# Shorter TensorE products and copies in a two-attention block with routed experts, and a rotary sum moved to GpSimd

## The diff under test

The bias of the second output projection is split into three bf16 rows and added by one bf16 product for both halves. The rank counts use half-precision operands. The bias of the up projection is one product of 512 columns in place of four of 128. The 32 negated maxima are transposed once instead of twice, and copied and moved as 32 rows of 128. The stack of the second attention is laid out so that the copy and the subtraction are one instruction each. Plain copies on GpSimd are written as (multiply, multiply). The rotary sum of the first attention is done by GpSimd instead of VectorE, and x1 as (add the negative mean, multiply) instead of (subtract the mean, multiply). `ORDER` is the same.

```diff
-        c_pick=np.where((q[:, None] < 3 * E) & (q[:, None] % E == np.arange(E * P // 2)[None, :] // (P // 2)), 0x3F803F80, 0
+        c_pick=np.where((q[:, None] < 3 * E * FC) & (q[:, None] % (E * FC) == np.arange(E * FC * P // 2)[None, :] // (P // 2)), 0x3F803F80, 0
...
-TILE_SHAPE = dict(c_pv="columns", f_pv="columns", d_mT="columns")
+TILE_SHAPE = dict(c_pv="columns", f_pv="columns")
...
+        out_parts = sb("out_parts", [P, D], BF16)
+        ones_bf = sb("ones_bf", [P, P], BF16)
...
-        stack2 = sb("stack2", [P, 2 * HQ, 32], F16)
+        stack2 = sb("stack2", [P, 8 * HQ + 4, HD], F16)
...
-        nm2 = sb("nm2", [P, T, NH])
-        mT2 = sb("mT2", [NH, 2, S], F16)
+        nm2 = sb("nm2", [P, P])
+        mT2 = sb("mT2", [T * NH, 2, P], F16)
...
-        hot = sb("hot", [P, T, E])
+        hot = sb("hot", [P, T, E], F16)
+        beforeh = sb("beforeh", [P, P], F16)
...
+        def stack_rows(first, slot, apart):
+
+            units = stack2[:, first:first + 2 * apart, :].rearrange("p (a u) e -> p a u e", a=2)[:, :, 0:4 * HQ, :]
+            return units.rearrange("p a (h k) e -> p a h k e", k=4)[:, :, :, slot, :]
+
+        q_rows = stack2[:, 0:4 * HQ, :].rearrange("p (h k) e -> p h (k e)", k=4)
+        k_rows = stack2[:, 4 * HQ + 1:8 * HQ + 1, :].rearrange("p (h k) e -> p h (k e)", k=4)
+        high = stack_rows(0, 0, 4 * HQ + 1)
+        high2 = stack_rows(0, 1, 4 * HQ + 2)
+        low = stack_rows(0, 2, 4 * HQ)
...
-                    sp.dma_start(up_parts[E * j:E * j + E, :], b_three[:, j, 0:E * FF // P]).then_inc(parts_in, 16)
-                    sp.dma_start(down_parts[E * j:E * j + E, :], b_three[:, j, E * FF // P:]).then_inc(parts_in, 16)
+                    sp.dma_start(up_parts[E * FC * j:E * FC * (j + 1), :], b_three[:, j, 0:E * FF // P]).then_inc(parts_in, 16)
+                    sp.dma_start(down_parts[E * FC * j:E * FC * (j + 1):FC, :], b_three[:, j, E * FF // P:]).then_inc(parts_in, 16)
...
             def d_mT(n):
                 pe.wait_ge(m_v.sem, m_v.upto(n, "nm"))
                 claim("d_mT", n)
-                for t in range(T):
-                    mm = nc.tensor.transpose(bank("d_mT", n)[0:NH, t * P:(t + 1) * P], nm2[:, t, :], eye)
-                mm.then_inc(n_t.sem, 1)
+                nc.tensor.transpose(bank("d_mT", n)[:, 0:P], nm2[:], eye).then_inc(n_t.sem, 1)
...
+                nc.tensor.matmul(out2[:, 0:T * D].rearrange("p (t d) -> p t d", t=T), ones_bf[:],
+                                 out_parts[:].rearrange("p (a d) -> p a d", a=1).broadcast_to([P, T, D]), start=True, stop=False)
                 for t in range(T):
-                    nc.tensor.matmul(out2[:, t * D:(t + 1) * D], oT2[:, t * P:(t + 1) * P], w_out2[:], start=True, stop=False)
-                    mm = nc.tensor.matmul(out2[:, t * D:(t + 1) * D], ones[0:1, :], b_out2[0:1, :], start=False, stop=True)
+                    mm = nc.tensor.matmul(out2[:, t * D:(t + 1) * D], oT2[:, t * P:(t + 1) * P], w_out2[:],
+                                          start=False, stop=(t == T - 1))
...
-                nc.tensor.matmul(out2[:, 0:T * E], before, hot[:].rearrange("p t e -> p (t e)"),
+                    pe.wait_ge(s_v.sem, s_v.upto(0, "before"))
+                nc.tensor.matmul(out2[:, 0:T * E], beforeh[:], hot[:].rearrange("p t e -> p (t e)"),
                                  start=True, stop=True)
-                nc.tensor.matmul(out2[:, T * E:2 * T * E], ones, hot[:].rearrange("p t e -> p (t e)"),
+                nc.tensor.matmul(out2[:, T * E:2 * T * E], blank[:, 0:P], hot[:].rearrange("p t e -> p (t e)"),
...
+                if s < JOINED:
+                    e = expert_of[s]
+                    nc.tensor.matmul(bank("g_up", s)[:, 0:FF], up_parts[:], pick[:, bass.ds(e * FF, FF)], start=True, stop=False)
                 for c in range(FC):
                     mm = nc.tensor.matmul(bank("g_up", s)[:, c * P:(c + 1) * P], w_up[:, s % 8, c * P:(c + 1) * P],
-                                          t_hT[:, s % 2, :], start=True, stop=s >= JOINED)
-                    if s < JOINED:
-                        e = expert_of[s]
-                        mm = nc.tensor.matmul(bank("g_up", s)[:, c * P:(c + 1) * P], up_parts[:, c * P:(c + 1) * P],
-                                              pick[:, bass.ds(e * P, P)], start=False, stop=True)
+                                          t_hT[:, s % 2, :], start=s >= JOINED, stop=s >= JOINED or c == FC - 1)
...
-                nc.scalar.copy(mT2[:, n % 2, :], bank("d_mT", n)[0:NH, 0:S]).then_inc(n_s.sem, 1)
+                nc.scalar.copy(mT2[:, n % 2, :], bank("d_mT", n)[0:T * NH, 0:P]).then_inc(n_s.sem, 1)
...
-            def a_add(n):
-                dve.wait_ge(a_v.sem, a_v.upto(n, "in"))
-                nc.vector.tensor_tensor(rot1[:], rot1[:], sw1[:], ALU.add).then_inc(a_v.sem, 1)
...
-                dve.wait_ge(a_v.sem, a_v.upto(n, "rot"))
+                dve.wait_ge(a_g.sem, a_g.upto(n, "rot"))
...
             def p_bias(n):
                 dve.wait_ge(fold_t.sem, fold_t.upto(0, "x3"))
                 nc.vector.tensor_tensor(b_out2[:], bank("p_fold3", n)[:, 0:D], b_out2[:], ALU.add).then_inc(fold_v.sem, 1)
+                dve.wait_ge(fold_v.sem, fold_v.upto(0, "sum"))
+                dve.wait_ge(s_p.sem, s_p.upto(0, "parts"))
+                nc.vector.tensor_copy(out_parts[0:1, :], b_out2[0:1, :]).then_inc(fold_v.sem, 1)
+                dve.wait_ge(fold_v.sem, fold_v.upto(0, "top"))
+                nc.vector.tensor_tensor(b_out2[0:1, :], b_out2[0:1, :], out_parts[0:1, :], ALU.subtract).then_inc(fold_v.sem, 1)
+                dve.wait_ge(fold_v.sem, fold_v.upto(0, "rest"))
+                nc.vector.tensor_copy(out_parts[32:33, :], b_out2[0:1, :]).then_inc(fold_v.sem, 1)
+                dve.wait_ge(fold_v.sem, fold_v.upto(0, "middle"))
+                nc.vector.tensor_tensor(b_out2[0:1, :], b_out2[0:1, :], out_parts[32:33, :], ALU.subtract).then_inc(fold_v.sem, 1)
+                dve.wait_ge(fold_v.sem, fold_v.upto(0, "less"))
+                nc.vector.tensor_copy(out_parts[64:65, :], b_out2[0:1, :]).then_inc(fold_v.sem, 1)
...
             def d_hi(n):
                 dve.wait_ge(d_v.sem, d_v.upto(n, "qkv1"))
                 wait(dve, d_u, n - 1, "kT")
-                q3 = qk2[:].rearrange("p (h e) -> p h e", e=HD)
-                nc.vector.tensor_copy(stack2[:, :, 0:HD], q3).then_inc(d_v.sem, 1)
+                nc.vector.tensor_copy(high, qk2[:].rearrange("p (a h e) -> p a h e", a=2, e=HD)).then_inc(d_v.sem, 1)
 
             def d_lo(n):
                 dve.wait_ge(d_v.sem, d_v.upto(n, "hi"))
-                q3 = qk2[:].rearrange("p (h e) -> p h e", e=HD)
-                nc.vector.tensor_tensor(stack2[:, 0:HQ, 2 * HD:3 * HD], q3[:, 0:HQ], stack2[:, 0:HQ, 0:HD],
-                                        ALU.subtract)
-                nc.vector.tensor_tensor(stack2[:, HQ:, HD:2 * HD], q3[:, HQ:], stack2[:, HQ:, 0:HD],
-                                        ALU.subtract).then_inc(d_v.sem, 1)
+                nc.vector.tensor_tensor(low, qk2[:].rearrange("p (a h e) -> p a h e", a=2, e=HD), high, ALU.subtract
+                                        ).then_inc(d_v.sem, 1)
...
-                nc.vector.tensor_scalar(nm2[:].rearrange("p t h -> p (t h)"),
-                                        mx2[:].rearrange("p t i g -> p (t i g)"), -1.0 / MS, -65504.0,
+                nc.vector.tensor_scalar(nm2[:, 0:T * NH].rearrange("p (h t) -> p t h", t=T),
+                                        mx2[:].rearrange("p t i g -> p t (i g)"), -1.0 / MS, -65504.0,
                                         ALU.mult, ALU.max).then_inc(m_v.sem, 1)
...
-            nc.gpsimd.memset(stack2[:, :, 3 * HD:], 0.0).then_inc(s_p.sem, 1)
+            nc.gpsimd.memset(stack2[:], 0.0).then_inc(s_p.sem, 1)
...
+            nc.gpsimd.memset(out_parts[:], 0.0).then_inc(s_p.sem, 1)
+            nc.gpsimd.memset(ones_bf[:], 1.0).then_inc(s_p.sem, 1)
...
+            def a_add(n):
+                pool.wait_ge(a_v.sem, a_v.upto(n, "in"))
+                nc.gpsimd.tensor_tensor(rot1[:], rot1[:], sw1[:], ALU.add).then_inc(a_g.sem, 1)
...
             def move(dst, src):
-                return nc.gpsimd.tensor_scalar(dst, src, 1.0, None, ALU.mult)
+                return nc.gpsimd.tensor_scalar(dst, src, 1.0, 1.0, ALU.mult, ALU.mult)
...
-                move(stack2[:, 0:HQ, HD:2 * HD], stack2[:, 0:HQ, 0:HD])
-                move(stack2[:, HQ:, 2 * HD:3 * HD], stack2[:, HQ:, 0:HD]).then_inc(d_p.sem, 1)
+                move(high2, high).then_inc(d_p.sem, 1)
...
+                nc.gpsimd.tensor_scalar(minus1[:, n % 2], mv1[:, n % 2, :, 0], -1.0, 0.0, ALU.mult, ALU.add).then_inc(c_p.sem, 1)
...
-                    last = nc.gpsimd.tensor_scalar(x1[:, n % 4, t, :], r1[:, n % 2, t, :], mv1[:, n % 2, t, 0:1],
-                                                   rl1[:, n % 2, 0, t:t + 1], ALU.subtract, ALU.mult)
```

(2 more changed lines are left out.)

## The computation

```python
# x: 16 sequences x 256 positions x 128; 16 heads of 8
# first block: attention with RMS-normed q and k, rotary embedding, tanh cap, causal mask, 4 kv heads
q = _apply_rope(_rms_norm(q), cos, sin)        # x1*cos - x2*sin, x2*cos + x1*sin
k = _apply_rope(_rms_norm(k), cos, sin)
scores = jnp.tanh(scores / CAP) * CAP          # masked, softmax, times v
x = _layernorm(x + y @ w_o)
# second block: attention with biases, then one of 8 experts for each row
q = (hn @ wq + bq) ...                         # softmax(q k / sqrt(8)) v, 16 kv heads
x = x + (o @ wo + bo)
hn2 = _layernorm(x, ln2_g, ln2_b)
idx = jnp.argmax(hn2 @ gate_w + gate_b, axis=-1)
mid = relu(einsum('th,ehf->etf', hn2, w1) + b1[:, None, :])
y = einsum('etf,efh->eth', mid, w2) + b2[:, None, :]
x = _layernorm(x + y[idx])
```

## Baseline

| what | value |
|---|---|
| median of 3 runs | 573.23 us (572.97 to 573.94) |
| span of the profiled execution | 566.2 us |
| TensorE busy (PE) | 512.2 us, 90% |
| VectorE busy (DVE) | 449.4 us, 79% |
| ScalarE busy (ACT) | 407.6 us, 72% |
| GpSimd busy (POOL) | 360.2 us, 64% |
| chain that ended last | PE 55%, DVE 15%, ACT 10%, issue 9%, DMA 4%, POOL 3% |
| 280 to 360 us (80 us) | PE 77.31, DVE 73.94, ACT 69.43, POOL 55.89 us busy |

### Its profile

How to read it: one execution, slowest core, us unless ns; L and a number is a source line. 1 busy time by engine, 2 the same in 40 slices (tenths; PEclk the granted TensorE clock), 3 DMA queues, 4 the chain that set the end, 5 groups by cost and what they waited for, 6 DMA issues and landing times.

```text
span 566.2 us, 15651 instructions
## 1 busy us (share of the span) xinstructions
PE 512.2 (90%) x5478; PEld 320.4 (57%) x5478; DVE 449.4 (79%) x1210; ACT 407.6 (72%) x566; POOL 360.2 (64%) x599
## 2 busy tenths in 40 slices
PE   3988899899999999999899999999999999988981
PEld 2754444545455454646445566575655666687971
DVE  0636968998898899799989999999998887573542
ACT  0297858887997988879798798786986374535660
POOL 3168844667767674876765867758774273375564
PEclk9999989999999999999999999999999999999997
DMA  5702000000100000100103410000042059356450
GB/s 132 199 2 78 11 2 1 12 1 14 50 2 30 3 11 2 37 15 12 40 31 96 122 51 25 18 2 25 23 127 74 7 194 308 108 180 196 131 143 8
DMA packets 32636, 35.67 MB, mean 63 GB/s; under 512 B 7802, under 2 KB 24608, under 8 KB 32560
## 3 DMA queue, kind: packets, MB, share of 16 engines
q1 hardware_dynamic: 28564, 26.93, 16.7%
q0 software_dynamic: 2784, 6.43, 3.2%
q10 hardware_dynamic: 1212, 1.32, 0.8%
HBM read 21.73 MB, written 13.23 MB: 62 GB/s over the span
## 4 chain that ended last, share of the span: by engine, by line
PE 55%; DVE 15%; ACT 10%; issue 9%; DMA 4%; SPq 3%; POOL 3%; POOLq 0%; DVEq 0%; ACTq 0%
PE out L920 8%; DVE mx L1359 6%; PE out L803 5%; PE ring_s L906 4%; PE ring_s L886 4%; PE ring_p L1006 4%; ACT p L1060 4%; PE ring_p L1022 3%; ACT p L1114 3%; PE ring_p L857 3%; PE ring_s L790 3%; ACT p L1066 2%; PE out L808 2%; PE out L938 2%; PE out L939 2%
## 5 line engine op out<-in xcount | busy, mean ns | idle before, releaser
L1359 DVE TENSOR_REDUCE mx<-ring_s 128x4 f32<-128x1024 f32 x128 | 154.0, 1219 | 10.7 <-PE ring_s L886 9.1
L1114 ACT ACTIVATE p<-ring_s 128x1024 f32<-128x1024 f32 x128 | 127.0, 1030 | 25.3 <-PE ring_s L906 23.6
L1060 ACT ACTIVATE p<-ring_s 128x1024 f32<-128x1024 f32 x96 | 97.1, 1029 | 15.1 <-PE ring_s L790 14.7
L1594 POOL TENSOR_SCALAR_AFFINE_SELECT p<-p 128x512 f32<-128x512 f32 (+1 forms) x96 | 75.5, 801 | 42.5 <-ACT p L1066 42.1
L1598 POOL TENSOR_SCALAR stack<-stack 128x256 f16<-128x256 f16 (+1 forms) x96 | 64.5, 693 | 51.6 <-DVE stack L1243 33.7
L1066 ACT ACTIVATE p<-p 128x2048 f32<-128x2048 f32 x64 | 94.5, 1489 | 0.3
L920 PE MATMUL out<-p,v 128*32 128x256 f32 x1024 | 67.2, 384 | 0.7 <-ACT p L1114 0.4
L1665 POOL DMA_INDIRECT out<-t_y,t_row x39 | 40.3, 1032 | 27.8 <-DVE t_y L1525 18.9
L886 PE MATMUL ring_s<-kc,qs 32*128 32x256 f16 x512 | 47.6, 274 | 7.4 <-DVE mx L1359 2.8
L906 PE MATMUL ring_s<-qs,kc 32*128 32x256 f16 x512 | 45.5, 272 | 4.2 <-DMA qs<-mT 2.1
L1022 PE MATMUL ring_p<-w_down,t_midT 128*128 x312 | 45.1, 288 | 0.0
(11 more groups left out here) (201 smaller groups left out, 1081.5 us busy)
## 6 DMA issues: line engine op xcount, KB each, us to landing
w_up<-in_L_ffn_w SPq DMA_DIRECT2D x39, 256.0 KB, 2.9
routed_rows<-padrow SPq DMA_DIRECT2D x8, 660.0 KB
t_row<-routed_rows SPq DMA_DIRECT2D x39, 132.0 KB, 2.2
xs<-in_L_attn_x SPq DMA_DIRECT2D x16, 128.0 KB, 2.2
routed_rows<-padrow SPq DMA_DIRECT2D x7, 132.0 KB, 2.2
out<-t_y,t_row POOLq DMA_INDIRECT x39, 2.9
routed_rows<-row,pos POOLq DMA_INDIRECT x32, 2.6
small<-in_c_small ACTq DMA_DIRECT2D x1, 500.0 KB, 4.6
```

Of the source, the lines that this page charges most:

```text
L1060: nc.scalar.activation(p1[:, u], bank(f"b_sc{u}", n)[:], ACT.Tanh, scale=float(ISQ / CAP)).then_inc(b_s.sem, 1)
L1114: nc.scalar.activation(p2[:, u], bank(f"e_sc{u}", n)[:], ACT.Exp, scale=float(ISQ)).then_inc(e_s.sem, 1)
L1359: nc.vector.tensor_reduce(mx2[:, t, 2 * pair:2 * pair + 2, 2 * k:2 * k + 2], bank(f"d_mx{j}", n)[:].rearrange("p (z g s) -> p z g s", z=2, ...
L1594: nc.gpsimd.affine_select(out=w, in_=w, compare_op=ALU.is_ge, fill=0.0, base=0, pattern=[[0, w.shape[1]], [1, P]], channel_multiplier=-1). ...
```

## Measured

Faster: a run takes 1.5% less time than it did.

| | median us | executions |
|---|---|---|
| kernel before | 573.59 | 4, from 572.97 to 580.69 |
| changed kernel | 564.29 | 4, from 562.17 to 566.51 |
| ratio | 0.9845 | interval 0.980 to 0.989 |

What follows compares the result with a forecast made beforehand. TensorE was taken as the bound, 97% busy with VectorE at 92% and ScalarE at 87%. Its terms came to some 24 us, half counted on, less 1 to 2 us at the start: 561 us, range 552 to 570.

Steps and rivals of the forecast that it cites:

- largest term: Second output projection on TensorE: bf16 bias product replaces the fp32 one, 0.9 us less a batch, 14 us in 16 batches.
- The rank counts: On TensorE, one of each pair of 262 ns instructions falls away in half precision: 0.3 us a batch, 5 us.
- The transposes of the maxima: On TensorE, they save 0.1 us a batch, 2 us.
- The up projection: On TensorE, one bias product in place of four saves 0.1 to 0.15 us for each of 23 tiles, 3 us.
- The step: VectorE and ScalarE, close behind TensorE, end last more often, so only half of TensorE's 24 us is counted on.
- the 1 to 2 us that the prediction gives back at the start: Start of the kernel: 1 to 2 us lost to the longer bias chain, larger fills and larger pick table.
- the rotary sum there would find room: GpSimd gains a 320-element sum, 0.9 us each, 14 us in all; it waits long enough for VectorE and ScalarE.
- The way to the other side: GpSimd's sum delays masks and stack copies 0.9 us a batch, 14 us on the path: 577 us; slower overall 0.07.
- the 8 us that VectorE was relieved of: VectorE loses the first attention's rotary sum, 493 ns a batch, 8 us.
- x1 in its new form should give some back: On GpSimd, x1's new form was to return some of the time the rotary sum adds; no size given.

## Afterwards

### Why the prediction was right

**What carried the gain.** The prediction was 561 us, with 552 to 570 as its range; 564.3 us was measured, where the kernel before took 573.6. Its largest term was the bias of the second output projection, an fp32 product beside each half, replaced by one bf16 product: 14 of 24 us of TensorE's time. That is the main cause. With this one piece undone and all the rest of the change kept, the kernel took 571.3 us, ratio 1.004 (1.001 to 1.008) to the kernel before: no gain left. The part takes 0.73 us in each batch where it took 1.73.

Times of one kernel follow the mean clock that TensorE was granted: in 69 executions of the kernel before they fall by 4.5 us for each percent. Moved along that line to one clock, 0.974, the kernel before stands at 571.8 us, the changed kernel at 564.0 and the one without the new projection bias at 570.9, so 6.9 of 7.8 us hang on that piece. "At equal clock" below means this.

**Sizes.** The term was 0.9 us a batch and came to 1.0, so 16 us in all. The rank counts were put at 0.3 us a batch and went from 0.62 to 0.21 us, 6.5 us in all. The transposes of the maxima were put at 2 us and gave 1: one transpose of 0.33 us where the two took 0.39. The up projection was put at 0.1 to 0.15 us a tile; the median of the 23 tiles went from 1.52 to 1.28 us, 5.5 us in all. Together 29 us instead of 24. Each is read from the start of a part's first product to the end of its last, which holds some overlap with the next part.

**Why only 9 of them arrive.** The prediction counted on half, because VectorE and ScalarE would end last. The step held for VectorE, and its factor was too high: 9.3 of 29 us is a third, and 7.8 at equal clock about a quarter. In the two traced executions TensorE's busy time fell by 18.8 us and the span by 5.8, so 13 us turned into idle time. (About 5 us of the way from 29 to 18.8 are the 10.3 us more that the changed kernel's trace has at the half clock, an estimate at half of them; the rest was not placed.) Added up by what ended the wait, the idle time before TensorE's products went from 10.9 to 21.1 us for VectorE, from 9.9 to 11.8 for ScalarE and from 15.5 to 16.7 for DMAs. So three quarters of the new idle time (10.2 of 13.3 us, from 38.8 to 52.1 in all) are a wait for VectorE; the part of the step that names ScalarE hardly shows. Waits in the second attention of the changed kernel, around the maxima of its scores and the products that follow (who waited <- for whom: us in total, times, longest; PEld is TensorE's weight load):

```profile
ACT p L1129 <- PE ring_s L919: 25.3, 39, 3.8
...
DVE mx L1379 <- PE ring_s L901: 15.4, 30, 1.5
PEld ring_s L901 <- DVE mx L1379: 15.0, 31, 1.3
...
PEld ring_s L919 <- DMA qs<-mT: 6.2, 11, 2.0
...
PEld ring_p L909 <- DVE nm L1386: 5.2, 9, 0.8
```

and three of these waits in the kernel before:

```profile
PEld ring_s L886 <- DVE mx L1359: 12.6, 29, 1.2
...
DVE mx L1359 <- PE ring_s L886: 9.1, 22, 1.0
...
PEld ring_p L895 <- DVE nm L1366: 1.4, 3, 0.5
```

L901 makes the scores whose maxima VectorE takes at L1379, L1386 negates them, and L909 transposes them. TensorE's weight load for these scores waits for the maxima for 15.0 us, 12.6 before, the transpose for the negated maxima for 5.2 us, 1.4 before, and the reduction waits for TensorE for 15.4 us, 9.1 before. The scores have two buffers and both engines a fixed order, so each waits for the other at times. That a shorter product elsewhere turns into such a wait is how we read these rows; no run changed the buffers or the order.

The granted clock, which the prediction does not have, is not a second reason, though the two traces suggest it, with 20.5 us at the half level instead of 10.2. The traced execution of the kernel before has a mean clock of 0.985, where 69 others have 0.975 on average, and the four of the changed kernel have 0.973. On the line above that difference is under 1 us. As far as these averages tell, the clock costs both kernels alike. What the change brings is idle time of TensorE in which the clock can be bought back: 122 filler products there took the changed kernel from 564.3 to 559.6 us, with the median clock going from 0.974 to 0.990. The same rule applied to the kernel before, 78 fillers, raised its clock from 0.977 to 0.987 and its time from 570.1 to 571.1 us.

**Luck.** That 561 us came within 4 us of the measured time is in part luck: terms 5 us too small and a share of half, which was guessed and not worked out, err to opposite sides. The sum is loose as well: 573.2 us less half of 24 is 561, and the 1 to 2 us that the prediction gives back at the start are not in it. They were not seen either: the second output projection of the first batch starts at 97.6 us in the changed kernel's trace, at 98.3 before.

**GpSimd.** That the rotary sum there would find room was right, and 863 ns is close to the estimate of 0.9 us. The way to the other side, delays by that sum eating up all savings (577 us), did not come about: with the sum back on VectorE the kernel took 563.5 us. But the 8 us that VectorE was relieved of were no help either. VectorE's busy time fell by 5.3 us only; among what got longer are the split of the first stack, from 501 to 558 ns, and the copy of the second, from 452 to 511 ns. That "x1 in its new form should give some back" was undersized: the new forms, with one copy in place of two in the second attention, take 31 us off GpSimd net of the sum. They are worth nothing alone (without any of TensorE's savings the kernel took 572.6 us). With the old forms of x1 and of the copies and all the rest of the change it took 571.3 us, but 566.1 at equal clock, so 5 of these 7 us go with a lower clock (0.964) and 2 do not.

**What stays open.** Whether the projection counts because TensorE is occupied for less time or because its result comes 1 us sooner was not separated. Nor was it shown that the new forms on GpSimd are needed: TensorE's part without them gave six executions between 558.0 and 571.7 us, too far apart to price it, though 565.1 ± 0.8 at equal clock is most of the gain. Why the old forms come with a lower clock was not found, nor why the old form of x1 costs 4 us in the raw median and nothing at equal clock, while the old copies, the larger work, cost nothing in either. The values at equal clock assume one slope for all kernels. And the whole change was executed only four times, not beside the variants, so differences of a microsecond or two between them are not to be relied on.

### What to carry to other kernels

When a bound engine is relieved, look at the busy share of the engines behind it before counting on the whole of it; here 29 us off an engine at 97%, with VectorE at 92%, brought 9. An fp32 product with one contracted row cost as much here as a full one (0.41 and 0.42 us on the chain, two instructions each), so the bias was worth splitting into half-precision rows and adding once for both halves. Do not compare the clocks of two single traces: here they stood at 0.985 and 0.974, while the averages over many executions were 0.975 and 0.973. After such a saving try to buy clock back: fillers in the new gaps brought up to 5 us in the changed kernel and none in the old one, and with the rotary sum left on VectorE they make the fastest version, 557.7 us.

### What the runs showed of the hardware

A form of the same arithmetic can halve an instruction on GpSimd: (multiply by 1) took 856 ns for 256 half-precision values in each partition, (multiply by 1, multiply by 1) 403 ns; (subtract, multiply) took 841 ns for 128 floats, (add, multiply) 478 ns. The tensor-tensor sum of 320 floats took 863 ns on GpSimd and 493 ns on VectorE, 1.75 times as long. The Trainium skill, "GPSIMD Engine Reference", section "8. Key points", puts VectorE at about twice as fast for elementwise work; the trace agrees roughly.

The half level of the clock stretched the same projection part from 0.73 to 1.28 us in one batch of the changed kernel, in the stretch of 251 to 255 us. Falls in that trace came after short stretches in which TensorE was idle in part (in 188 to 190 us it was busy for 1.18 of 2 us). How much is lost differs between executions of the same program: in 69 of them the mean clock goes from 0.954 to 0.988 and the time from 564 to 581 us, with a correlation of -0.94.
